# A decoder layer on eight cores: the second own scan of a state one weighing later

### What is the reference?

```python
# x: 2048 x 256; inner width 512, 16 states
delta = softplus(dt_lr @ W_dt.T + dt_bias); A = -exp(A_log)
dA  = exp(einsum('bld,dn->lbdn', delta, A))
dBu = einsum('bld,bln,bld->lbdn', delta, Bp, u)
def step(h, inp):                       # over the 2048 positions
    h = inp[0] * h + inp[1]
    return (h, h)
_, hs = lax.scan(step, zeros, (dA, dBu))
y = einsum('lbdn,bln->bld', hs, Cp) + D_skip * u
y = (y * silu(gate)) @ W_out.T
x = layernorm(x + y)
# then cross-attention over 1601 keys with 16 heads, and the feed-forward part
```

### Which lines change?

The second scan of a state is issued after the third weighing behind the first scan, where it was issued after the second. There are two scans for each state, so the condition that is dropped was always met. The order of the work on the other engines is as before, and so are all waits.

```diff
                     for n, first in enumerate(SCANS_AT):
-                        if p in (first, first + 2) and (p - first) // 2 < len(CUTS_OF[n]):
-                            own_scan(n, (p - first) // 2)
+                        if p in (first, first + 3):
+                            own_scan(n, (p - first) // 3)
```

### Where does the old version spend its time?

How to read it: one execution, slowest core, us unless ns; L and a number is a source line. 1 busy time by engine, 2 the same in 40 slices (tenths; PEclk the granted TensorE clock), 3 DMA queues, 4 the chain that set the end, 5 groups by cost and what they waited for, 6 DMA issues and landing times.

```text
span 422.9 us, 7286 instructions; the slowest of 8 cores (419.4 to 422.9 us)
## 1 busy us (share of the span) xinstructions
PE 392.5 (93%) x2748; PEld 244.8 (58%) x2748; DVE 354.0 (84%) x405; ACT 310.5 (73%) x469; POOL 158.9 (38%) x124
## 2 busy tenths in 40 slices
PE   4999979858899999999999999999999999999995
PEld 3555434536567666666666666668864555555574
DVE  1996998979788999999999999996579888887344
ACT  2467999968998979797979797840545777777543
POOL 0001070428787666666666666670120000000000
PEclk9999989997999999999999999999999999999999
DMA  6694020424650010101010000499138992000000
GB/s 175 176 274 130 1 92 0 109 41 69 66 112 4 1 51 2 50 2 51 2 42 11 28 23 2 142 154 152 31 84 135 129 225 50 2 2 3 2 0 28
DMA packets 23008, 28.03 MB, mean 66 GB/s; under 512 B 7938, under 2 KB 18531, under 8 KB 22564
## 3 DMA queue, kind: packets, MB, share of 16 engines
q1 hardware_dynamic: 21628, 26.57, 29.2%
q0 software_dynamic: 144, 0.82, 1.2%
q10 hardware_dynamic: 1200, 0.14, 0.2%
HBM read 23.41 MB, written 4.12 MB: 65 GB/s over the span
## 4 chain that ended last, share of the span: by engine, by line
PE 53%; DVE 18%; issue 14%; ACT 10%; DMA 3%; POOL 2%; DVEq 0%; SPq 0%; ACTq 0%; POOLq 0%
PE tiled_ps L1511 9%; DVE weighted L1808 8%; PE in_ps L325 7%; PE pv_ps L1652 6%; PE max_ps L1581 5%; PE exp_ps L1616 5%; PE sum_ps L1528 4%; PE out_ps L1549 3%; DVE h L1831 3%; PE v_ps L1562 2%; PE h_ps L1542 1%; DMA scratch_kd<-kpart 1%; DMA w_in<-in_WinT 1%; DVE half L1846 1%; ACT decay L573 1%
## 5 line engine op out<-in xcount | busy, mean ns | idle before, releaser
L1808 DVE TENSOR_TENSOR weighted<-tiled_ps,duT 128x1024 f32<-128x1024 f32 x112 | 130.1, 1210 | 8.7 <-PE tiled_ps L1511 8.2
L1511 PEld LDWEIGHTS tiled_ps<-ident,decay 128*128 128x128 f32 x888 | 96.4, 141 | 49.4 <-ACT decay L1338 32.0
L1338 ACT ACTIVATE decay<-S,A 128x896 f32<-128x896 f32 x120 | 114.5, 1038 | 0.0
L1511 PE MATMUL tiled_ps<-ident,decay 128*128 128x128 f32 x888 | 110.8, 276 | 2.0 <-ACT decay L580 1.1
L1384 ACT ACTIVATE PT<-exp_ps 128x512 f32<-128x512 f32 (+1 forms) x104 | 56.3, 596 | 24.9 <-PE exp_ps L1616 24.5
L1846 DVE TENSOR_REDUCE half<-max_ps 128x1 f32<-128x802 f32 x64 | 61.2, 988 | 9.3 <-PE max_ps L1581 8.9
L1528 PE MATMUL sum_ps<-weighted,Bm 128*2 128x512 f32 x448 | 58.3, 592 | 4.4 <-DVE weighted L1808 4.4
L1428 POOL TENSOR_TENSOR hC<-h,C_spread 128x512 f32<-128x512 f32 x26 | 30.9, 1188 | 50.2 <-DVE h L1831 50.2
L1831 DVE TENSOR_TENSOR_SCAN h<-dA,dBu 128x514 f32<-128x514 f32 x32 | 44.4, 1390 | 1.0
L1417 POOL TENSOR_TENSOR dBu<-du_own,B_spread 128x1024 f32<-128x1024 f32 x16 | 38.3, 2395 | 1.9 <-DMA B_spread<-scratch_bcd 1.9
L1616 PE MATMUL exp_ps<-Qg,Kg 102*128 102x256 bf16 (+1 forms) x208 | 33.6, 273 | 0.7 <-DVE Qg L1860 0.7
(11 more groups left out here) (205 smaller groups left out, 537.3 us busy)
## 6 DMA issues: line engine op xcount, KB each, us to landing
Kg<-scratch_kd SPq DMA_DIRECT2D x24, 200.1 KB
scratch_kd<-kpart SPq DMA_DIRECT2D x6, 384.0 KB, 7.5
B_spread<-scratch_bcd SPq DMA_DIRECT2D x8, 256.0 KB, 4.1
xT<-in_xT_before SPq DMA_DIRECT2D x4, 451.0 KB, 7.3
C_spread<-scratch_bcd SPq DMA_DIRECT2D x7, 256.0 KB, 3.7
mask_first<-in_mask SPq DMA_DIRECT2D x1, 1601.0 KB, 11.4
ctx<-in_ctxT SPq DMA_DIRECT2D x3, 512.0 KB, 8.2
pos_all<-in_kpos SPq DMA_DIRECT2D x1, 800.5 KB, 8.3
```

Source lines behind the costliest of these rows:

```text
L1338: act.activation(E[:, q % EB, d, :], S[:, d, p * SW:(p + 1) * SW], ACT.Exp, scale=A[:, d, n:n + 1]).then_inc(s["exp_done"], 1)
L1511: mm = pe.transpose(tiled[p % TB][:, j, d * P:(d + 1) * P], E[:, (SPANS * n + b * SPANS // NB) % EB, d, at:at + P], keep["ident"][:])
L1808: dve.tensor_tensor(W[:, p % WB], tiled[p % TB][:], duT[:, 2 * i:2 * i + 2, :], ALU.mult).then_inc(s["mult_done"], 1)
```

### What were the times without the change?

| | before |
|---|---|
| median of 3 runs | 426.27 us (425.89 to 427.31) |
| profiled execution, its time | 424.66 us |
| its span on the slowest core (core 4) | 422.9 us |
| busy: TensorE, VectorE, ScalarE, GpSimd | 93%, 84%, 73%, 38% |
| weighings, 112, VectorE | 130.1 us, mean 1210 ns; 8.7 us idle before them, 8.2 of it for transposed tiles |
| own scans, 32, VectorE | 44.4 us, mean 1390 ns |
| GpSimd hC, 26 | 30.9 us, mean 1188 ns; 50.2 us idle before them, for a scan |
| GpSimd dBu, 16 | 38.3 us, mean 2395 ns |
| granted TensorE clock, core 4 | 0.986 of full speed |

### Did it help?

New time over old: 1.0316, so slower.

| | before | changed |
|---|---|---|
| median time | 426.08 us (4 runs, 425.88 to 427.31) | 440.06 us (4 runs, 438.10 to 440.97) |
| ratio to before | | 1.0316, 95% interval 1.0275 to 1.0356 |
| profiled execution: time, span of the slowest core | 424.66, 422.9 us | 438.10, 436.3 us (core 5) |
| own scans, 32 | 44.4 us, mean 1390 ns | 58.1 us, mean 1819 ns |
| idle before weighings, for transposed tiles | 8.2 us | 5.3 us |

The change makes the kernel 3.2% slower, 14.0 us. The forecast was 437.4 us with a range to 439.5: the direction and most of the size came as forecast, but the time lies 0.6 us above the range.

The account below looks back on a forecast made before the run. VectorE was taken to set the pace, TensorE close behind, with GpSimd's dBu deciding by holding scans; 10.1 us over twelve intervals plus 1.14 us for the last second scan, all 11.2 us reaching the end, gave 437.4 us, range 433.5 to 439.5.

Parts of the forecast that it names:

- the last one of the sum: From the gated y to the kernel's end: GpSimd's chain and TensorE's output sum hang on the scan, so all 11.2 us arrive.
- The main cause: First scans, now starting deep in GpSimd's dBu, stand still until it ends; every state meets this; slower had chance 0.89.
- TensorE's rhythm: Rival in a follow-up's forecast: the scan's place among the weighings costs, so time stays at 437 us or more; no chance given.
- The size of the hold: Per state between weighings: 11.76 us, 0.84 more than before; twelve intervals cost 10.1 us, the later last second scan 1.14 more.
- The gain from an even spread: VectorE's half-microsecond waits for transposed tiles behind a group's turn could be won back, at most some 3 us over the kernel.
- GpSimd isn't slowed: Where a scan overlaps a GpSimd instruction: only the scan stands still, ending 1.09 us behind it; GpSimd loses no time.

### Why was the prediction nearly right, and what it left out?

The forecast was 437.4 us (433.5 to 439.5); the kernel took 440.06 us, against 426.08 before. The step that failed is the last one of the sum: it carried 11.2 us of held scans from the gated y to the end of the kernel and added nothing behind it. There GpSimd's gating product took 0.8 us longer, and on some cores TensorE's clock fell, for up to 3.4 us more.

**The main cause, forecast and shown.** The first scans of states 1 to 12 now start while GpSimd forms a dBu, and they stand still until it ends: scans that took 1.61 and 1.28 us take 2.72 and 2.37 us, and a group of two states 23.47 us instead of 21.83. Up to the last of these scans that adds 10.8 us, of the 14.0 us that the kernel lost. With the scans at the changed places and only half of GpSimd's add into y moved away from behind the second scan, the loss fell from 3.2% to 0.35%. With three quarters of each dBu left out, the changed place was even 2.9 us faster than the old one (422.41 against 425.34 us). So neither the place among the weighings nor TensorE's rhythm costs anything; the overlap with GpSimd does.

The Trainium skill, SBUF — State Buffer, section "Who interferes with whom", says the same: a VectorE instruction with two SBUF inputs and a GpSimd instruction that reads SBUF want one shared pair of ports, the one that starts first has it to its end, and the other fully blocks. The traces agree: every held scan ends 1.08 to 1.09 us behind GpSimd's instruction, whatever the overlap, and the weighings, with one input in PSUM, take 1.21 us on average in both kernels.

**The size of the hold: nearly right.** The prediction gave a state 11.76 us and put 11.2 us on the path up to the gated y. Measured: 11.73 us for a state, and 10.82 us more up to the second scan of state 12, the last one between weighings.

**The gain from an even spread: right.** It said that the waits of half a microsecond behind the turn of a group could go, some 3 us. The idle time for transposed tiles went from 8.2 to 5.3 us, and with three quarters of dBu left out, so that no scan was held there, it came out as the 2.9 us above.

**"GpSimd isn't slowed": wrong.** That was read from cases in which GpSimd had started first. At the end of the stage a scan now starts 0.46 us ahead of GpSimd's gating product, and the product ends 2.14 us behind that scan, after 3.14 us instead of 2.36. It is on the path to the output projection, +0.76 us.

**The term that was left out: the clock.** The sum carried 11.2 us to the end as they were. But behind the later gated y TensorE waits 2.10 us, where it waited 0.19, and on some cores the granted clock then falls to the 1.2 GHz level for some 3 to 7 us. From the end of the gating product to the norm such a core takes 16.3 to 18.0 us instead of 14.6. On the slowest core of the profile that is 3.3 us, and 10.8 + 0.8 + 3.3 = 14.9 us, less 0.3 us at the end, make up its growth of 14.5 us. With unused matmuls in that wait no core fell to that level, on 16 cores in two executions; with the wait, 17 of 24 did. The Trainium skill, TensorE: Matmul & The Clock Gate, section "What's actually happening", has the clock set by how busy the array has been lately. The trace fits: on the slowest core TensorE ran matmuls for 0.05 us between 289.00 and 291.00, and the clock was 0.50 right behind; but five of the eight cores had the same wait and stayed at 1.00.

The time is that of the slowest of eight cores, so a core's 3.3 us do not all reach it. In the profiled execution the next slowest core, with its clock up, took 435.2 us against 436.3, so the fall cost 1.1 us there. In a second profiled execution of the same kernel six cores fell, and the slowest span was 439.7 us, with the slowest core of full clock at 437.1: 2.6 us. This is an estimate from the spans of the cores, and takes it that no core waits for another. With the 11.6 us that every core loses it gives 12.7 to 14.2 us, and the median grew by 14.0. The runs themselves do not settle the share: filling the wait with four unused matmuls gave a ratio of 1.0271, beside 1.0304 without them on the same chip, and either interval holds the other value.

### What carries over to other kernels?

Before a VectorE instruction with two SBUF inputs is moved, look at what GpSimd runs at its new place, and not only at the chain of waits: the hold shows as a longer duration, not as a wait. Two or three instructions of one shape with odd durations in the trace before (1.61 and 2.77 us beside 1.28) were enough to forecast the hold of a scan to 0.03 us for each state. They showed it one way round only, with GpSimd first: that GpSimd is held in its turn could not be read from them, and an order of starts that the trace doesn't have is to be taken as open. When a hand-over to TensorE gets later, add what its clock may do behind the new wait, and count only what the slowest core gets of it.

### What did the hardware show that was not expected?

The hold works both ways in one place: a scan that started 0.46 us ahead made GpSimd's product take 3.14 us instead of 2.36, and the next scan then stood still under that product, for 3.30 us instead of 1.28. And a wait of 2.1 us was enough for TensorE's clock to fall on three cores in one execution, on six in another and on all eight in a third, of a kernel with a wait of 2.2 us, with the same program on every core of each. On one of the two chips of the experiments the clock also read 0.81 on some cores, for 5 to 15 us, while TensorE was busy without a break.
